# Wide routing comparisons, expert tiles placed later, and a windowed softmax over merged key halves

### What is the reference?

```python
# x: (4, 512, 128), float32; d = 128
xn = layernorm(x)
out = x + attention_layer(xn) + expert_layer(xn)

# attention_layer: 16 heads of 8, blocks of 32 queries, each sees its own and the previous block
scores = einsum("bhncd,bhnkd->bhnck", Qb, Kw) / sqrt(8)      # k runs over 64 keys: previous, own
band = (kk > qi) & (kk <= qi + 32)                           # 32 of the 64 keys stay for each query
p = softmax(where(band, scores, -inf));  o = einsum("bhnck,bhnkd->bhncd", p, Vw)
# + gated linear recurrence, output projection, layernorm, MLP 128 -> 512 -> 128 with gelu

# expert_layer: 8 experts, each token goes to its best 2
routing_weights, selected = top_k(xhat @ router_w + router_b, 2)
eo = gelu((xhat * ln_w[e] + ln_b[e]) @ w1[e] + b1[e]) @ w2[e] + b2[e]
out = layernorm(sum(softmax(routing_weights) * eo[selected]))
```

### What does the change do?

The 64 single comparisons that build `inblk` and `inpos` become three wide ones; GpSimd multiplies `inblk` by the token numbers. `PLAN` puts no step ahead of the softmax of sequence 0, and one more step in sequence 1. In the softmax the mask matmul goes; VectorE copies the previous block's scores over those of the own block where the band wants them (in the first block a large negative number), and maximum, subtraction, exponential and transposition work on 256 columns instead of 512. GpSimd then parts the 256 transposed columns into two halves of 256 by multiplying with two 0/1 masks, since the multiplication by values still needs 64 keys. The denominators are summed from the unparted 256, and the second sum is placed ahead of the last value matmuls. Some buffers are shared that were separate.

```diff
-PLAN = ((0, 0, 1, 3, 1, 2, 1, 1, 1, 1, 1, 1),
-        (1, 1, 1, 1, 1, 1, 1, 1, 1, 1, 0, 1),
+PLAN = ((0, 0, 0, 0, 3, 2, 2, 1, 1, 1, 1, 1),
+        (1, 1, 1, 1, 1, 1, 1, 1, 1, 1, 1, 1),
         (1, 1, 1, 1, 1, 1, 1, 1, 1, 1, 0, 1),
         (1, 2, 2, 1, 0, 0, 0, 0, 0, 0, 0, 0))
...
-    q, k = p[:, None] % W, np.arange(2 * W)[None, :]
-    band = (k > q) & (k <= q + W)
-    c[:, C_MASK:C_MASK + 2 * W] = np.where(band & (k >= W), 0.0, NEG)
-    c[:, C_MASK + 2 * W:C_MASK + 4 * W] = np.where(band, 0.0, NEG)
+    a, w = p[:, None] % W, np.arange(W)[None, :]
+    c[:, C_MASK:C_MASK + W] = w > a
+    c[:, C_MASK + W:C_MASK + 2 * W] = a > w
+    c[:, C_MASK + 2 * W:C_MASK + 3 * W] = a <= w
...
+            def split(b, c):
+                pool.wait_ge(dve_pT, NCH * b + c + 3)
+                if c == 0:
+                    pool.wait_ge(pe_pv, b + 1)
+                    if b == 0:
+                        pool.wait_ge(pe_place, 1)
+                k = slice(2 * c, 2 * c + 2)
+                pool.tensor_tensor(pT[:, k, :, :, :].rearrange("p a g s q -> p (a g) s q"),
+                                   pS[:, k, :, :].rearrange("p a g q -> p (a g) q").unsqueeze(2).to_broadcast(
+                                       [P, 2 * HG, 2, W]),
+                                   const[:, C_MASK + W:C_MASK + 3 * W].rearrange("p (s q) -> p s q", s=2).unsqueeze(1
+                                       ).to_broadcast([P, 2 * HG, 2, W]), ALU.mult).then_inc(pool_pT, 1)
...
+                for c in range(NCH):
+                    split(b, c)
...
+                    pool.wait_ge(inblk_ready, 1)
+                    pool.tensor_tensor(inblk[:, :, :], inblk[:, :, :], valf[:, :].unsqueeze(2).to_broadcast(
+                        [P, K * T, NT]), ALU.mult).then_inc(pool_val, 1)
...
-                        if i % 8 == 0:
-                            pe.wait_ge(onehot_ready, i // 8 + 1)
+                        if i == 0:
+                            pe.wait_ge(pool_val, 1)
+                        if i % T == 0:
+                            pe.wait_ge(onehot_ready, i // T + 1)
...
-                for s in range(2):
-                    for g in range(HG):
-                        last = mm(out[g * W:(g + 1) * W, q], const[:, C_BLK:C_BLK + W], pT[:, k, g, s, :],
-                                  start=(s == 0), stop=(s == 1), skip_group_check=True)
+                for g in range(HG):
+                    last = mm(out[g * W:(g + 1) * W, q], const[:, C_BLK:C_BLK + W], pS[:, k, g, :],
+                              start=True, stop=True)
...
-                        m0 = maskb[:, 0:4 * W].rearrange("p (a k) -> p a k", a=2).unsqueeze(2).to_broadcast([P, 2, HG, 2 * W]) \
-                            if c == 0 else maskb[:, 2 * W:4 * W].unsqueeze(1).to_broadcast([P, 2 * HG, 2 * W])
-                        mm(S[c % 2][:, :], identb[:, :], m0, start=True, stop=False, skip_group_check=True)
                         for k in range(2):
                             j = 2 * c + k
                             for m in range(4):
                                 last = mm(S[c % 2][m * W:(m + 1) * W, k * 256:(k + 1) * 256],
                                           qT[:, j * W:(j + 1) * W], kx[:, m, :, j * W:(j + 2) * W],
-                                          start=False, stop=(k == 1), skip_group_check=True)
+                                          start=True, stop=True)
                         last.then_inc(pe_scores, 1)
...
-                        pe.wait_ge(dve_pT, NCH * b + n + 3)
+                        if n == NCH - 1:
+                            pe.wait_ge(act_gate, b + 1)
+                            pe.wait_ge(dve_pT, NCH * b + NCH + 2)
+                            sums(GB, 1)
+                        pe.wait_ge(pool_pT, NCH * b + n + 1)
                         if n:
                             pv(2 * n - 1, False)
                         last = pv(2 * n, n == 0)
-                        if n == NCH - 3:
+                        if n == NCH - 4:
                             pe.wait_ge(act_drive, b + 1)
                             sums(GC, 0)
                 last = pv(NBLK - 1, False)
                 last.then_inc(pe_pv, 1)
-                pe.wait_ge(act_gate, b + 1)
-                sums(GB, 1)
...
-            v.tensor_copy(blkf[:, :], blki[:, :, :].rearrange("p k t -> p (k t)"))
-            link(stt(posf[:, :], blki[:, :, :].rearrange("p k t -> p (k t)"), -float(P), flat, ALU.mult, ALU.add))
-            for i in range(K * T):
-                ts(inblk[:, i, :], iota[:, 0:NT], blkf[:, i:i + 1], const[:, C_VAL + i:C_VAL + i + 1],
-                   ALU.is_equal, ALU.mult)
-            for i in range(K * T):
-                ins = ts(inpos[:, i, :], iota[:, :], posf[:, i:i + 1], None, ALU.is_equal)
-                if i % 8 == 7:
-                    ins.then_inc(onehot_ready, 1)
-
+            stt(posf[:, :], blki[:, :, :].rearrange("p k t -> p (k t)"), -float(P), flat, ALU.mult, ALU.add
+                ).then_inc(pos_ready, 1)
+            link(v.tensor_copy(blkf[:, :], blki[:, :, :].rearrange("p k t -> p (k t)")))
+            tt(inblk[:, :, :], iota[:, 0:NT].unsqueeze(1).to_broadcast([P, K * T, NT]),
+               blkf[:, :].unsqueeze(2).to_broadcast([P, K * T, NT]), ALU.is_equal).then_inc(inblk_ready, 1)
+            v.wait_ge(pos_ready, 1)
+            for half in (slice(0, T), slice(T, K * T)):
+                tt(inpos[:, half, :], iota[:, :].unsqueeze(1).to_broadcast([P, T, P]),
+                   posf[:, half].unsqueeze(2).to_broadcast([P, T, P]), ALU.is_equal).then_inc(onehot_ready, 1)
...
+                        own = s3[:, :, W:2 * W]
+                        behind = const[:, C_MASK:C_MASK + W].bitcast(I32).unsqueeze(1)
                         v.wait_ge(pe_scores, NCH * b + NCH + c + 1)
-                        v.tensor_reduce(smax[:, c % 2, :], s3, AX_X, ALU.max).then_inc(dve_max, 1)
+                        if c == 0:
+                            v.copy_predicated(own[:, 0:HG, :], behind.to_broadcast([P, HG, W]),
+                                              neg[:, :].unsqueeze(1).to_broadcast([P, HG, W]))
+                            v.copy_predicated(own[:, HG:8, :], behind.to_broadcast([P, HG, W]),
+                                              s3[:, HG:8, 0:W]).then_inc(dve_merge, 1)
+                        else:
+                            v.copy_predicated(own, behind.to_broadcast([P, 8, W]), s3[:, :, 0:W]).then_inc(dve_merge, 1)
+                        v.wait_ge(dve_merge, NCH * b + c + 1)
+                        v.tensor_reduce(smax[:, c % 2, :], own, AX_X, ALU.max).then_inc(dve_max, 1)
                         v.wait_ge(dve_max, NCH * b + c + 1)
 
                         if c >= 2:
                             v.wait_ge(act_exp, NCH * b + c - 1)
-                        tt(sc[:, c % 2, :].rearrange("p (u k) -> p u k", u=8), s3,
-                           smax[:, c % 2, :].unsqueeze(2).to_broadcast([P, 8, 2 * W]), ALU.subtract
+                        tt(sc[:, c % 2, :].rearrange("p (u k) -> p u k", u=8), own,
+                           smax[:, c % 2, :].unsqueeze(2).to_broadcast([P, 8, W]), ALU.subtract
                            ).then_inc(dve_sub, 1)
                     if c >= 1:
                         i = c - 1
                         v.wait_ge(act_exp, NCH * b + i + 1)
-                        v.transpose(pT[:, 2 * i:2 * i + 2, :, :, :].rearrange("p a g s q -> p (a g s q)"),
+                        v.transpose(pS[:, 2 * i:2 * i + 2, :, :].rearrange("p a g q -> p (a g q)"),
                                     pr[:, i % 2, :]).then_inc(dve_pT, 1)
```

More of the change, by code:

```diff
@@ L39 @@
 C_MASK = C_BLK + W
-C_RESET = C_MASK + 4 * W
+C_RESET = C_MASK + 3 * W
 C_IE = C_RESET + E * T
@@ L143, in program @@
         ow = sb("ow", [P, D])
-        wdrive = sb("wdrive", [P, D])
+        wdrive = bw
         wv = sb("wv", [P, D])
-        identb = sb("identb", [P, P], BF16)
-        maskb = sb("maskb", [P, 4 * W], BF16)
+        neg = sb("neg", [P, W])
         ones = sb("ones", [P, P])
@@ L167, in program @@
         blki = sb("blki", [P, K, T], I32)
-        blkf = sb("blkf", [P, K * T])
-        posf = sb("posf", [P, K * T])
+        blkf = sb("blkf", [P, K * T], F16)
+        posf = sb("posf", [P, K * T], F16)
+        valf = sb("valf", [P, K * T], F16)
         iota = sb("iota", [P, P], F16)
@@ L173, in program @@
         oid = sb("oid", [P, NT], I32)
-        tcmp = sb("tcmp", [1, NT, E])
         texpf = sb("texpf", [1, 2, NT])
@@ L188, in program @@
         smax = sb("smax", [P, 2, 8])
-        sc = sb("sc", [P, 2, 512])
-        pr = sb("pr", [P, 2, 512])
-        xrT = pr
+        sc = sb("sc", [P, 2, 8 * W])
+        pS = sb("pS", [P, NBLK, HG, W])
+        pr = sb("pr", [P, 2, 8 * W])
         pT = sb("pT", [P, NBLK, HG, 2, W])
@@ L201, in program @@
         ln2 = sb("ln2", [P, 8, TB])
-        hh = sb("hh", [P, SEQ])
+        hh = oT
         hT = sb("hT", [P, SEQ])
@@ L208, in program @@
```

(35 more changed lines are left out.)

### What did one profiled run look like?

One profiled execution on the slowest core, in us unless ns is written; L12 is line 12 of the kernel. 1 busy time (PEld: TensorE's weight loads), 2 busy tenths in 40 slices (PEclk: granted clock), 3 DMA queues, 4 the chain that ended last, 5 costly groups with the idle time before them and its releaser, 6 DMA issues.

```text
span 287.8 us, 6195 instructions
## 1 busy us (share of the span) xinstructions
PE 210.0 (73%) x2247; PEld 153.7 (53%) x2247; DVE 203.8 (71%) x544; ACT 150.5 (52%) x351; POOL 113.4 (39%) x112
## 2 busy tenths in 40 slices
PE   0047502088969999896999998979999979677800
PEld 0032301085539988553879783546997835336600
DVE  3895899605998715999852179998224399985994
ACT  1057630165359788734674795355577933538300
POOL 1450000865005777720565766035642430241550
PEclk9997975559999999999999999999999999999955
DMA  6736000876003998830156877004666009100004
GB/s 198 191 112 181 0 1 2 295 281 191 5 2 95 278 298 317 229 105 0 39 176 201 224 217 257 7 3 126 183 197 191 27 21 267 30 1 2 0 0 146
DMA packets 23024, 36.68 MB, mean 127 GB/s; under 512 B 2833, under 2 KB 16402, under 8 KB 22994
## 3 DMA queue, kind: packets, MB, share of 16 engines
q1 hardware_dynamic: 20498, 31.17, 35.1%
q0 software_dynamic: 2496, 5.12, 6.3%
HBM read 30.58 MB, written 5.70 MB: 126 GB/s over the span
## 4 chain that ended last, share of the span: by engine, by line
DVE 42%; PE 37%; issue 10%; DMA 5%; ACT 3%; POOL 2%; SPq 0%; DVEq 0%; POOLq 0%
PE S L882 10%; PE EO L893 10%; DVE smax L1087 7%; DVE sc L1092 6%; DVE pT L1098 5%; DVE rden L1103 5%; DMA xg<-token_rows,gid 3%; PE OV L865 2%; DVE pT L1017 2%; PE GA L858 2%; DMA x<-in_x 2%; DVE pT L1020 2%; PE GB L858 2%; DVE xhat L962 1%; DVE comb L1199 1%
## 5 line engine op out<-in xcount | busy, mean ns | idle before, releaser
L478 POOL DMA_INDIRECT xg<-token_rows,gid x39 | 42.4, 1088 | 65.2 <-DVE gid L1033 31.5
L485 POOL DMA_INDIRECT expert_rows<-eo,oid x39 | 42.7, 1095 | 33.8 <-DVE eo L1163 29.2
L646 ACT ACTIVATE heT<-S,pk 128x128 f32<-128x128 f32 x156 | 44.8, 375 | 9.7 <-PE S L882 9.2
L1163 DVE TENSOR_TENSOR eo<-EO,pk 128x128 f32<-128x128 f32 x39 | 11.3, 289 | 52.6 <-PE EO L893 48.0
L882 PE MATMUL S<-xeT,pk 128*128 128x128 f32 x312 | 44.0, 287 | 0.0
L893 PE MATMUL EO<-pk,heT 128*128 128x128 f32 x312 | 42.4, 279 | 0.6 <-DVE eo L1163 0.6
L613 ACT ACTIVATE pr<-sc 128x512 f32<-128x512 f32 x32 | 20.2, 630 | 42.4 <-DVE sc L1092 42.4
L882 PEld LDWEIGHTS S<-xeT,pk 128*128 128x128 f32 x312 | 40.6, 203 | 1.6 <-issue 1.4
L893 PEld LDWEIGHTS EO<-pk,heT 128*128 128x128 f32 x312 | 38.8, 195 | 1.1 <-ACT heT L646 0.6
L656 ACT ACTIVATE xeT<-XT,pk 128x128 f32<-128x128 f32 x39 | 18.1, 463 | 31.0 <-PE XT L874 30.7
L794 PE MATMUL S<-kx,qT 128*32 128x256 f32 x512 | 34.3, 385 | 0.0
(11 more groups left out here) (186 smaller groups left out, 354.6 us busy)
## 6 DMA issues: line engine op xcount, KB each, us to landing
pk<-in_pk SPq DMA_DIRECT2D x39, 579.0 KB, 5.2
token_rows<-xhat SPq DMA_DIRECT2D x8, 256.0 KB, 3.4
pk<-expert_rows SPq DMA_DIRECT2D x8, 256.0 KB, 4.9
x<-in_x SPq DMA_DIRECT2D x4, 256.0 KB, 3.7
xg<-token_rows,gid POOLq DMA_INDIRECT x39, 4.6
expert_rows<-eo,oid POOLq DMA_INDIRECT x39, 4.6
m<-in_m SPq DMA_DIRECT2D x2, 256.0 KB, 4.5
out<-comb SPq DMA_DIRECT2D x2, 256.0 KB, 2.5
```

What stands on the lines that cost most here:

```text
L478: pool.indirect_dma_start(xg[:, u, :], None, xh_d, bass.IndirectOffsetOnAxis(ap=gid[:, t:t + 1], axis=0)).then_inc(row_in[u], 16)
L485: pool.indirect_dma_start(es_d, bass.IndirectOffsetOnAxis(ap=oid[:, t:t + 1], axis=0), eo[:, u, :], None).then_inc(row_out[u], 16)
L646: ins = act.activation(heT[:, u, c * P:(c + 1) * P], S[u][:, c * P:(c + 1) * P], ACT.Gelu, bias=pk[:, b1 + c:b1 + c + 1])
```

### How fast was the old version?

| | |
|---|---|
| median of three runs | 288.24 us (287.03 to 289.55) |
| profiled execution: time, span | 289.63 us, 287.8 us |
| busy: PE, DVE, ACT, POOL | 210.0, 203.8, 150.5, 113.4 us |
| chain that ended last, largest engines | DVE 42%, PE 37%, issue 10%, DMA 5% |
| softmax, DVE, mean of one of 32: smax L1087, sc L1092, pT L1098 | 659, 691, 702 ns |
| softmax, PE, busy in all: scores L794, mask L790 | 34.3, 12.4 us |
| one expert tile on PE at full clock, L882 and L893 (chain) | 0.89 us and 0.89 us |
| granted PE clock, 50 to 61 us and 61 to 68 us | 0.50 and 0.63 |
| GpSimd issue of one gather or scatter, L478, L485 | 1088, 1095 ns |
| combining adds L1184 of 128 x 1024, the two of them | 1225 and 2802 ns |

### What was predicted before the run?

Bounds: one-hot building and the wait for expert tiles before sequence 0's softmax, then VectorE's pace in each softmax. From 288.2 us, 14 for the earlier start and 7 for the softmax gave about 267 us, range 257 to 277.

### Did it help?

New time over old: 0.971, so faster.

The changed kernel takes 279.89 us (median of four runs, 279.45 to 280.87), against 288.24 us for the kernel before on the same chip. The ratio is 0.971, with a 95% interval of 0.968 to 0.975. (A fourth execution of the kernel before, 291.73 us, was in a slower state and is in none of these figures.) The prediction had 267 us, with a range of 257 to 277. The sign was right and the size was not: 8.4 us came of the 21 that were forecast. The profiled execution has a span of 279.0 us, 8.8 us less than before.

The account below looks back on a forecast made before the run.

Parts of the forecast that it names:

- the wide comparisons with the later tiles: Before sequence 0's softmax: earlier start, less the low clock and returning expert work, worth about -14 us.
- the merged softmax alone: In the softmax: -11 us from shorter VectorE operations, less tails and 2 us for contention, worth -7 us.
- The early start: Ahead of sequence 0's softmax: it can start near 50 us, 19 us earlier; comparisons take about 6 us instead of 11.7.
- a low clock: At the earlier first softmax: TensorE's clock still at half, estimated to cost 1.5 us.
- The softmax itself: Per softmax chunk: four VectorE operations of about 424 ns, 1.70 us in place of 2.05; 32 times, -11 us.
- GpSimd's cost: In the softmax: GpSimd's parting writes 512 columns, should cost 1278 ns and stays below VectorE's pace.
- contention in the softmax: Between GpSimd and VectorE: 2 us allowed for their hindering each other.
- The stated way to a slower kernel: In the softmax: partings of 2.6 us make GpSimd set the pace, ending near 297 us; chance of slower 0.04.
- the price of the moved expert work: Expert work moved from ahead of sequence 0's softmax comes back: about two steps of 1.85 us, 3.7 us in all.
- the tail behind the last parting: Behind each softmax's last chunk: GpSimd's parting adds a tail, partly under the reciprocal, 0.5 us, four times.

### Why was the prediction wrong in size?

The main cause: the stretch behind each softmax (its tail), from VectorE's first reciprocal to the end of the output projection, grew from four times 5.06 us to 12.13, 7.35, 6.70 and 6.39 us. That gives back 12.3 us. Of these, 5.7 come with the expert steps that now stand in the tail of sequence 0; with the wide comparisons and the later tiles alone that tail was already 10.79 us. The other 6.6 come with the merged softmax. The prediction had nothing for the first, and 2 us for the second.

So each half of the change brought less than half of what it was set at: the wide comparisons with the later tiles, measured alone, 5.9 of 14 us, and the merged softmax alone 3.0 of 7.

Point by point:

- **The early start was right.** The prediction had the first softmax 19 us earlier, less 1.5 us for a low clock. The first maximum came at 52.39 us instead of 69.31, 16.9 us earlier. The one-hot matrices took 8 us rather than the 6 forecast; the 2 us more stand in the second wide comparison, 4360 ns beside the 2283 of the first.
- **The softmax itself was right.** Four operations of 405 to 435 ns replaced three of 659 to 702 ns. The last two sequences' softmaxes went from 15.6 to 12.54 us, near the forecast. The first two got less, 13.68 and 13.81 us. The first began at a low clock (0.55 from 52.3 to 57.0 us), for which the prediction had set 1.5 us; in the second GpSimd came late. With the old placement and the parting all four took 12.54 or 12.55 us. The first merging copy, some 0.5 us a sequence, stands ahead of the first maximum and is not in these lengths.
- **GpSimd's cost was right, contention in the softmax was not there.** One parting took 1276 ns (1278 forecast), and the subtraction of 256 columns 424 ns, the duration of a 256-column operation before. The stated way to a slower kernel, partings of 2.6 us, did not occur.
- **The first failed step is the price of the moved expert work: "about two steps of 1.85 us, 3.7 us in all".** Four steps had stood ahead of the first softmax. Two of them went to the rest of sequences 0 and 1, where they cost 4.1 us, near the 3.7. The other two (three now stand ahead of sequence 0's output projection, where one stood) were set at nothing. With them the tail grew by 5.7 us (measured with the old softmax), so the moved work came to 9.8 us and not 3.7.
- **The second failed step is the tail behind the last parting: "0.5 us, four times".** It was sized from the last parting alone, partly hidden under a reciprocal, and not from all that stands between the last value matmul and the projection. The merged softmax made the four tails 1.3, 2.3, 1.6 and 1.3 us longer, 6.6 us instead of 2.

What the tail of sequence 0 is made of: with the old softmax, the wide comparisons and the later tiles alone made it 10.79 us, 5.7 more than before. ScalarE's normalising of eight tiles (3.17 us) stood ahead of the first expert rows, TensorE stood idle for them, and the clock then fell to 0.50 for the layers behind. Moved ahead of the softmax, where ScalarE has nothing to do, that one piece of work brought the tail to 7.14 us with the clock at 1.00, and the kernel from 282.4 to 279.3 us (a ratio to the kernel before of 0.963 instead of 0.982). So about 3.7 us of the 5.7 are this wait and the clock that it cost; the other 2.1 remain with the three steps in their place. The 1.3 us more with the merged softmax are not the parting's, for without the parting this tail took 12.21 us. The same edit was not run together with the merged softmax, where the clock is low already as the tail begins (0.62 in its first 2.9 us); how much it would bring there is open.

In the kernel before, those steps had cost less than they seemed to. With the whole change but the old placement the kernel took 283.7 us, a ratio of 0.975 against 0.971 with the later tiles: a first softmax that starts 12.8 us earlier ended the profiled execution only 3.1 us earlier, and the intervals of the two ratios overlap. Tiles moved from a place where TensorE waits for gathers to one where it is full came back there. Putting the three steps behind the projection instead showed the same: the kernel took 283.1 us, and in its longest execution, the one profiled, the tail fell by 5.4 us and the rest of the sequence grew by 6.6, part of it at a low clock.

In the tails of sequences 1 to 3 the merged softmax brought two things: the wait for the last parting, and a lower clock. Without the parting these tails were 5.88, 5.88 and 5.58 us, so 1.5, 0.8 and 0.8 us went with it. The remaining 0.5 to 0.8 us stand beside a granted clock of 0.71, 0.71 and 0.64 there, where it was 1.00 before. But the clock does not always fall behind this softmax. In four such tails of other runs, each with the parting and one expert step, it stayed at 1.00, and they took 6.07 or 6.08 us: two with the merged softmax alone, one with the whole change and the old placement, one with the three steps put behind the projection. So at full clock the merged softmax with its parting adds 1.0 us to a tail, and in sequence 2 of the changed kernel the clock of 0.75 stands beside 0.6 us more. With the mask matmul and half the denominator matmuls gone, TensorE has less to do in the softmax (busy 10.0 of 14.4 us in sequence 1, against 13.3 of 15.7). Whether this relief lowers the clock was not tested, for example by putting the matmuls back without use; the four tails at 1.00 show that it does not always do so. Why it fell in some tails and not in others stays open.

In sequence 1 GpSimd also came late: its gathers and scatters, about 1.3 us apiece with the gap between them, ran until 116.2 us, and only then did it begin the partings. Rows of the changed kernel's timeline:

```profile
115.24 0.98 POOL L505 DMA_INDIRECT expert_rows<-eo,oid  x1 [0.30 <-issue]
116.24 3.74 POOL L466 TENSOR_TENSOR pT<-pS,const 128x512 f32<-128x512 f32 x3
...
118.82 0.43 DVE L1117 COPY_PREDICATED S<-const,S 128x256 f32<-128x256 int32 x1 [1.18 <-PE S L815]
```

Three partings run in one go to catch up, and VectorE waits 1.18 us for scores that TensorE could not write while it waited for GpSimd.

### What carries over to other kernels?

When work is moved off a wait, read in program order what each engine finds at the new place, ScalarE included: a piece of 3.17 us that stood there unnoticed cost a wait, and the lower clock behind it. Size the tail of a stage as its own chain (last producer, matmuls, next consumer) and not by its new operation alone, since in this kernel the softmax loop improved nearly as forecast, by 9.8 us, and the tails took back 12.3. Count every piece of work that is moved, at the place where it goes: here two of four steps were priced, and the two that were not cost 5.7 us.

### What did the runs show of the hardware?

**TensorE's clock fell behind a gap, not in it.** In the kernel with the old softmax and the later tiles it was granted 1.00 in the 2 us in which TensorE did nothing, and 0.50 from 74 to 76 us, when it was busy all the time; the layers there took 1.9 us instead of 1.06. In the run without that gap it stayed at 1.00. The Trainium skill, "TensorE: Matmul & The Clock Gate", What's actually happening, says that the throttled state is the default and that activity releases it; the two runs agree.

**GpSimd and VectorE seem to exclude each other on some operations.** The two wide comparisons of 2,048 elements and GpSimd's multiplication beside them have these durations in the changed kernel (instructions of a line: minimum, median and maximum in ns; then a timeline row):

```profile
L1044 DVE TENSOR_TENSOR pT<-iota,posf x2: 2283/3322/4360, 37.1 to 39.3; 128x2048 f16<-128x2048 f16 x2
```

```profile
37.34 4.18 POOL L518 TENSOR_TENSOR pT<-pT,valf 128x1248 f16<-128x1248 f16 x1 [20.53 <-DVE pT L1040]
```

VectorE's first comparison ends at about 39.4 us, GpSimd 2.1 us later at 41.5, and VectorE's second 2.1 us later still at about 43.65: the records fit three operations one behind the other, not side by side. The combining addition shows the same. It takes 2802 ns where it starts 0.6 us into an operation of GpSimd, and 1225 ns alone:

```profile
261.80 2.33 POOL L552 TENSOR_TENSOR comb<-comb,rstd 128x1024 f32<-128x1024 f32 x1 [0.49 <-DVE comb L1231]
262.41 2.80 DVE L1216 TENSOR_TENSOR comb<-pk 128x1024 f32<-128x1024 f32 x1
```

It ends 1.08 us behind GpSimd's end at 264.13. The Trainium skill, "GPSIMD Engine Reference", Specifications, says that GpSimd's SBUF interfaces are shared with VectorE and that contention comes with two-port modes or two SBUF inputs. These rows agree: both operations read two tensors in SBUF. The softmax agrees on the other side: its subtraction and merging copy read PSUM and its transposition reads one tensor, and none was slower beside GpSimd's partings: they took 424, 405 and 435 ns with them, and 424, 402 and 435 ns in the run without. That the two engines take turns is read from the records; no run was made to test it.
